# Half of the shared expert moved behind the routed experts, scatters kept in flight, and a new order at the two ends of the attention

## The chip, the cores and the metric

The kernel runs on one core of one Trainium2 chip. The metric is the device time of one execution in microseconds (us); the smaller, the better. The engines are PE (TensorE), DVE (VectorE), ACT (ScalarE), POOL (GpSimd) and SP (SyncE, which here only issues transfers). Each engine works through its own instructions in the order written and waits for the others on semaphores.

## What is computed

A sandwich of a block-sparse attention and a mixture of experts over 2048 tokens of 512 channels, everything in float32:

```
x = x + layernorm(attention(layernorm(x)))     # 16 heads of 32, rope, a mask of 64-token blocks,
                                               # softmax, values, output projection
h = layernorm(x)                               # the feed-forward part
t = rms_norm(h) * w_norm                       # "tokens"
probs = softmax(t @ w_router)                  # 32 experts, the best 4 of each token are kept
buf[e, pos] = t[token]                         # up to 256 places for each expert
y = (silu(buf @ w_gate) * (buf @ w_up)) @ w_down
routed = sum over the 4 experts of weight * y[expert, pos]
shared = sigmoid(t @ w_shared_gate) * ((silu(t @ sw_gate) * (t @ sw_up)) @ sw_down)   # inner width 1408
x = x + layernorm(h + routed + shared)
```

Of the mask one thing matters: with a dilation of one block every earlier block is seen, so the attention is causal in blocks of 64.

## The kernel before, in words

Constants: `T = 2048` tokens, `P = 128`, `NT = 16` tiles of 128 tokens, `QC = 512` tokens in a chunk, `NQ = 4` chunks, `QT = 4` tiles in a chunk, `NG = 4` groups of `HG = 4` heads, `NFS = 11` tiles of 128 of the shared expert's inner width. Products that need float32 accuracy are done in three passes (`PRODUCTS`): each operand is split into a high part (a copy that rounds, on ACT) and a low part (raw minus high, on DVE or POOL), and high*high, high*low and low*high are added up.

The program is a row of stages. Each is a block of one instruction list per engine, and at a block's end all engines meet at a barrier.

1. `project`: layer norm, queries, keys and values.
2. `attention`: 16 blocks (a group of heads by a chunk of queries). Block b has 4, 8, 12 or 16 steps, one for each tile of keys. A step has four score matmuls (line 691), four exponentials on ACT (line 743), four matmuls with the values (line 702). The sums of the exponentials (the denominators) come in two ways: for the steps in the list `added` POOL adds the `probs` tiles up in `sums` (line 654), and one group of matmuls with ones sums the sums (line 717); for the other steps PE sums the step's `probs` itself (line 710). There are six `probs` tiles, so a step's exponentials wait for the values and, where it is in `added`, for POOL's addition of the step six before. The softmax subtracts a true maximum. It is found ahead of time by 640 "units", each a matmul of queries with keys (line 675) and a reduction on DVE (line 782). When the units of a block are through, its maxima are negated, turned by PE (line 682), copied by ACT and written by four transfers into rows of the query tile (line 761); the first score of the block waits for these transfers. `attention_order` writes out in which order units, scores and values stand. In it `BEFORE` is the number of units of later blocks that come ahead of the first score of the first block.
3. `layer_norms`: output projection, layer norms, router logits; ahead of it POOL clears the 32 semaphores of the attention.
4. `route`: softmax, the best four, a place (`slots`) for each token and choice, the split of the first tile of shared weights, and the first gate and up product.
5. `shared_expert`: for each tile f of the inner width, for each chunk c: a gate and up product of 24 matmuls (line 1082), and a down product of 12 (line 1328), each of 512 columns. PE is one gate and up product ahead: it does `gate_and_up` of the next chunk (or, at the last chunk, of the next tile) and then `down` of this one. I call such a pair a round; there are 11 x 4 = 44. DVE does in a round `hidden_full` (line 1387), two additions to `acc` (line 1399), `hidden_lo` (line 1391), two more additions; in the round with c = 1 it then makes the low parts of the next tile's three weights (`split_weights`, line 1383). Beside it POOL scatters token numbers to the experts' places, 64 indirect transfers, each waited for before the next (line 1296); behind the last one the list is loaded and the tokens of the first expert are gathered.
6. `experts`: 32 routed experts.
7. `combine`: POOL gathers the four results of each token (64 indirect transfers, lines 1743 and 1726), DVE adds them to `acc` (line 1774) and takes mean and variance, ACT subtracts the mean, DVE adds `x1` (line 1801), SP stores. PE has nothing to do there.

Of the kernel before, what the change touches and what calls it, by code (L numbers as in the profile page):

```python
# [18 lines left out]
P = 128  # L19
# [24 lines left out]
NFS = FS // P  # L44
FT = [(0, 128), (128, 128), (256, 96)]
# [22 lines left out]
def hold(eng, held):  # L68

    eng.sem_inc(held, 1)  # L70
# [387 lines left out]
def attention_order(steps, units, first_step):  # L458
# [4 lines left out]
    TURN_STEPS, BEFORE = 3, 24  # L463
# [53 lines left out]
def attention(nc, signals, heads_dram, rows_dram, v, first_q, first_k, ctx_dram, ident):  # L517
# [4 lines left out]
    for b, (g, qc) in enumerate(blocks):  # L522
# [11 lines left out]
             for b, (g, qc) in enumerate(blocks)]  # L534
    first_den = [min(set(range(n)) - set(a)) for n, a in zip(steps_in, added)]
# [298 lines left out]
def layer_norms(nc, x_dram, ctx_dram, wo_t, w_norm_row, w_router, w_shared_gate, tokens_dram,  # L834
# [3 lines left out]
    with ExitStack() as ctx:  # L838
# [14 lines left out]
        held = m.sem("c_held")  # L853
        ob, tp, lg = m.ps("c_o", [P, NB, C]), m.ps("c_tp", [P, 2, KC, P]), m.ps("c_lg", [P, 2, 512])
        wo_in, w_in = m.sem("c_wo_in"), m.sem("c_w_in")
        ctx_in, x_in = ([m.sem(f"c_{n}_in{b}") for b in range(NB)] for n in ("ctx", "x"))
        o_ready = m.sem("c_o_ready")
        negmean_done = m.sem("c_negmean_done")
        o_centred_done = m.sem("c_o_centred_done")
        x1_done = m.sem("c_x1_done")  # L860
        x1_kept = m.sem("c_x1_kept")
        h_kept = m.sem("c_h_kept")
        h_done, sq_done = m.sem("c_h_done"), m.sem("c_sq_done")
        stats_done, mv_done = m.sem("c_stats_done"), m.sem("c_mv_done")
        var_ready, rstd_ready = m.sem("c_var_ready"), m.sem("c_rstd_ready")
        xf_done = m.sem("c_xf_done")
        xf_stored = [m.sem(f"c_xf_stored{b}") for b in range(NB)]
        turned = m.sem("c_turned")
        turn_copied = m.sem("c_turn_copied")
        xft_kept = m.sem("c_xft_kept")  # L870
        lg_ready = m.sem("c_lg_ready")
        lg_copied = m.sem("c_lg_copied")
# [214 lines left out]
def route(nc, before_dram, logits, best, slots, shared_gate, loads, splits, xfT, first_split, first_banks):  # L1087
# [6 lines left out]
    with ExitStack() as ctx:  # L1094
# [7 lines left out]
        spare, spare_i = m.sb("r_spare", [P, 1]), m.sb("r_spare_i", [P, 1], I32)  # L1102
        chosen = [m.sb(f"r_chosen{k}", [P, NT, E]) for k in range(K)]
# [9 lines left out]
        before_in, lanes_set = m.sem("r_before_in"), m.sem("r_lanes_set")  # L1113
        shifted, exp_done = m.sem("r_shifted"), m.sem("r_exp_done")
        mask_ready, counted, chain = m.sem("r_mask_ready"), m.sem("r_counted"), m.sem("r_chain")
        loaded, weights_hi, weights_split = m.sem("r_loaded"), m.sem("r_weights_hi"), m.sem("r_weights_split")
# [9 lines left out]
        @block.gpsimd  # L1126
        def _(pool):
            pool.iota(lane_i[:], pattern=[[0, NT], [1, E]], base=0, channel_multiplier=0).then_inc(lanes_set, 1)
            pool.wait_ge(lanes_set, 1)
            pool.iota(spare_i[:], pattern=[[0, 1]], base=SLOTS, channel_multiplier=1).then_inc(lanes_set, 1)  # L1130
            for n, (raw, hi, lo) in enumerate(splits):
                pool.wait_ge(weights_hi, n + 1)
                pool.tensor_tensor(lo, raw, hi, ALU.subtract).then_inc(weights_split, 1)
# [20 lines left out]
        def _(dve):  # L1154
# [7 lines left out]
            dve.wait_ge(lanes_set, 2)  # L1162
# [45 lines left out]
            dve.tensor_scalar(slots[:], slot[:].rearrange("p t k -> p (t k)"), spare[:, 0:1], None, ALU.add)  # L1208
            dve.tensor_tensor(best[:].rearrange("p (t k) -> p t k", k=K), top[:, :, 0:K], fits[:], ALU.mult)
# [11 lines left out]
def shared_expert(nc, sw_gate, sw_up, sw_down, raw, first_split, gp, up, ids_dram, y_dram, xfT, slots,  # L1221
# [7 lines left out]
    with ExitStack() as ctx:  # L1229
# [7 lines left out]
        zero_ids, zero_row = m.sb("s_zero_ids", [P, SLOTS // P + 1], I32), m.sb("s_zero_row", [P, C])  # L1237
        slot4 = m.sb("s_slot4", [P, 2 * K], I32)
        token, step = m.sb("s_token", [P, 2], I32), m.sb("s_step", [P, 2], I32)
        dp = m.ps("s_d", [P, QT, C])  # L1240
        w_in = [m.sem(f"s_w_in{b}") for b in range(2)]
        w_hi, w_split = m.sem("s_w_hi"), m.sem("s_w_split")
        gu_ready, silu_done = m.sem("s_gu_ready"), m.sem("s_silu_done")
        hid_done = m.sem("s_hid_done")
        hid_hi, hid_split = m.sem("s_hid_hi"), m.sem("s_hid_split")
        down_ready = m.sem("s_down_ready")
        down_used = m.sem("s_down_used")
        zeros_set, zeros_in = m.sem("s_zeros_set"), m.sem("s_zeros_in")
        token_set, slot4_set = m.sem("s_token_set"), m.sem("s_slot4_set")
        ids_in, held = m.sem("s_ids_in"), m.sem("s_held")  # L1250
        tables_in, all_scattered = m.sem("s_tables_in"), m.sem("s_all_scattered")
        ids_loaded, ids_copied, xg_in = m.sem("s_ids_loaded"), m.sem("s_ids_copied"), m.sem("s_xg_in")
        block = ctx.enter_context(nc.Block())
        LAST = NFS - 1
        assert NFS % 2 == 1

        @block.sync
        def _(sp):
# [6 lines left out]
            sp.dma_start(ids_dram.rearrange("(p n) o -> p (n o)", p=P), zero_ids[:]).then_inc(zeros_in, 16)  # L1265
# [17 lines left out]
        def _(pool):  # L1283
            pool.iota(token[:], pattern=[[P, 2]], base=0, channel_multiplier=1).then_inc(token_set, 1)
            pool.wait_ge(token_set, 1)
            pool.iota(step[:], pattern=[[0, 2]], base=2 * P, channel_multiplier=0).then_inc(token_set, 1)
            pool.wait_ge(token_set, 2)
            pool.wait_ge(zeros_in, 32)
            with pool.Fori(0, NT // 2) as i:
                pool.tensor_copy(slot4[:], slots[:, ds(i * (2 * K), 2 * K)]).then_inc(slot4_set, 1)  # L1290
                pool.wait_ge(slot4_set, i + 1)
                hold(pool, held)
                for b in range(2):
                    for k in range(K):
                        n = b * K + k
                        pool.indirect_dma_start(  # L1296
                            ids_dram, bass.IndirectOffsetOnAxis(ap=slot4[:, n:n + 1].bitcast(U32), axis=0),
                            token[:, b:b + 1], None).then_inc(ids_in, 16)

                        pool.wait_ge(ids_in, i * (2 * K * 16) + 16 * (n + 1))  # L1300
                        hold(pool, held)
                pool.tensor_tensor(token[:], token[:], step[:], ALU.add).then_inc(token_set, 1)
                pool.wait_ge(token_set, i + 3)
            pool.wait_ge(ids_in, NT * K * 16)
# [11 lines left out]
        def _(pe):  # L1316
            def gate_and_up(f, b, c):
                if c == 0:
                    pe.wait_ge(w_split, f * 3 + 3)
                pe.wait_ge(hid_done, f * NQ + (c + 1))  # L1320
                gate_and_up_products(pe, xfT, c, split[b][0:2], (gp[:, c % 2], up[:, c % 2])).then_inc(gu_ready, 1)

            def down(f, b, c):
                pe.wait_ge(hid_split, f * NQ + (c + 1))
                for t in range(QT):
                    pe.wait_ge(down_used, f * (NQ * QT) + (c * QT + t + 1))
# [5 lines left out]
            def tile(f, b, last=False):  # L1332
                for c in range(NQ):
# [618 lines left out]
```

## Time and profile before

| | us |
|---|---|
| median of 3 runs | 1886.69 |
| lowest and highest of them | 1885.1, 1889.65 |
| the profiled execution, its own time | 1890.24 |
| its span in the profile | 1888.3 |

| engine | busy us | share of the span |
|---|---|---|
| PE | 1587.3 | 84% |
| DVE | 1157.1 | 61% |
| POOL | 987.3 | 52% |
| ACT | 831.1 | 44% |

The span is the time from the first to the last instruction of the profiled execution. Shares are averages over stages with different limits, so they are read stage by stage. A matmul's duration includes its way through the array; matmuls overlap, so the pace is read from the starts of groups.

### The profile page before, as it was taken

What the parts mean: (1) busy time and instruction counts of PE and PEld (TensorE: products, weight loads), DVE (VectorE), ACT (ScalarE), POOL (GpSimd) and SP (SyncE); (2) the same over time, 40 slices, a digit from 0 to 9 for tenths busy, and PEclk for the clock granted to TensorE, in tenths of its full rate; (3) what the DMA queues carried; (4) which work ended last, traced back from release to release, by engine and by line L of the source; (5) the groups of instructions that cost most, each with busy time, mean ns of one, the idle gap of its engine ahead of it and who ended that gap; (6) DMA issues with size and microseconds to landing.
All of it is one profiled execution on the core that took longest, in us unless ns stands there. A gap on an engine that the chain in (4) does not pass through costs nothing. (4 is left out here: it accounts for less than half of the span.)

```text
span 1888.3 us, 26646 instructions
## 1 busy us (share of the span) xinstructions
PE 1587.3 (84%) x8721; PEld 1161.4 (62%) x8722; DVE 1157.1 (61%) x2028; ACT 831.1 (44%) x1629; POOL 987.3 (52%) x656
## 2 busy tenths in 40 slices
PE   6996898889888889479489999999799999999400
PEld 5775444444444443135368888887799999999400
DVE  7876887787687784057665555555555555555366
ACT  5663445555465556223312122121566666666201
POOL 2431166677667758725413211110677777776475
PEclk9998898999999999787589999999999999999755
DMA  4546411240320000052110110200667677776365
GB/s 169 178 157 167 95 43 43 59 97 24 76 60 24 23 12 7 10 177 92 57 41 18 20 30 17 61 27 3 225 231 245 230 247 229 241 235 215 100 197 171
DMA packets 125709, 205.57 MB, mean 109 GB/s; under 512 B 13176, under 2 KB 65656, under 8 KB 125624
## 3 DMA queue, kind: packets, MB, share of 16 engines
q1 hardware_dynamic: 104456, 148.48, 27.0%
q0 software_dynamic: 12288, 33.60, 5.6%
q10 hardware_dynamic: 8896, 22.62, 3.1%
q8 instruction: 37, 0.61, 0.1%
q14 instruction: 32, 0.26, 0.0%
HBM read 157.93 MB, written 46.74 MB: 108 GB/s over the span
## 5 line engine op out<-in xcount | busy, mean ns | idle before, releaser
L743 ACT ACTIVATE probs<-ring 128x512 f32<-128x512 f32 (+3 forms) x640 | 304.2, 540 | 256.8 <-PE ring L691 245.7
L782 DVE TENSOR_REDUCE tops<-ring 128x1 f32<-128x512 f32 (+3 forms) x640 | 348.3, 602 | 109.1 <-PE ring L675 107.2
L654 POOL TENSOR_TENSOR sums<-sums,probs 128x2048 f32<-128x2048 f32 (+3 forms) x96 | 361.7, 3768 | 44.6 <-ACT probs L743 33.4
L691 PE MATMUL ring<-q_stack,k_stack 114*128 114x512 f32 (+1 forms) x480 | 184.4, 403 | 12.8 <-DVE tops L782 8.0
L675 PE MATMUL ring<-k_stack,q_stack 112*128 112x512 f32 (+2 forms) x480 | 175.4, 390 | 17.7 <-DVE tops L782 15.8
L1296 POOL DMA_INDIRECT ids_scratch<-s_token,s_slot x64 | 64.4, 1006 | 211.3 <-DMA ids_scratch<-s_token,s_slot 204.8
L691 PEld LDWEIGHTS ring<-q_stack,k_stack 114*128 114x128 f32 x480 | 91.1, 194 | 126.6 <-ACT probs L743 49.6
L702 PE MATMUL pv<-probs,v 128*32 128x512 f32 (+3 forms) x1280 | 160.0, 574 | 4.9 <-ACT probs L743 4.3
L1550 PE MATMUL e_gu<-e_xgT,e_wg 128*128 128x256 f32 (+1 forms) x1152 | 152.1, 282 | 6.0 <-POOL e_wu L1515 6.0
L1515 POOL TENSOR_TENSOR e_wu<-e_wu_raw,e_wu 128x704 fp32r<-128x704 f32 x64 | 108.0, 1708 | 90.3 <-ACT e_wu L1592 90.3
L1550 PE MATMUL e_gu<-e_xgT,e_wu 128*128 128x256 f32 (+1 forms) x1152 | 150.9, 280 | 0.0
L1550 PEld LDWEIGHTS e_gu<-e_xgT,e_wg 128*128 128x128 f32 (+1 forms) x1152 | 144.5, 181 | 9.0 <-issue 6.3
L1561 PE MATMUL e_d<-e_wd,e_hid 128*128 128x512 f32 (+1 forms) x576 | 142.3, 400 | 2.4 <-DVE e_hid L1673 2.4
L1550 PEld LDWEIGHTS e_gu<-e_xgT,e_wu 128*128 128x128 f32 (+1 forms) x1152 | 141.4, 180 | 0.0
L1082 PE MATMUL s_g<-xfT,s_wg 128*128 128x512 f32 x528 | 134.2, 403 | 6.8 <-DVEq L1374 6.8
L1355 ACT ACTIVATE s_silu<-s_g 128x512 f32<-128x512 f32 x44 | 26.3, 599 | 251.8 <-PE s_u L1082 251.8
L1387 DVE TENSOR_TENSOR s_hid_full<-s_u,s_silu 128x512 f32<-128x512 f32 x44 | 30.5, 692 | 174.1 <-ACT s_silu L1355 174.1
L654 POOL TENSOR_TENSOR sums<-probs 128x2048 f32<-128x2048 f32 x12 | 54.9, 4575 | 157.2 <-ACT probs L743 97.9
L1519 POOL TENSOR_TENSOR e_wd<-e_wd_raw,e_wd 128x512 fp32r<-128x512 f32 (+1 forms) x96 | 133.8, 1420 | 0.0
L1082 PE MATMUL s_u<-xfT,s_wu 128*128 128x512 f32 x528 | 130.5, 395 | 0.0
L1660 DVE TENSOR_TENSOR e_wg<-e_wg_raw,e_wg 128x704 fp32r<-128x704 f32 x64 | 55.8, 913 | 118.9 <-ACT e_wg L1592 118.9
L1328 PE MATMUL s_d<-s_wd,s_hid 128*128 128x512 f32 x528 | 127.8, 391 | 0.6 <-DVE s_hid L1391 0.6
(187 smaller groups left out, 2881.2 us busy)
## 6 DMA issues: line engine op xcount, KB each, us to landing
e_wg_raw<-in_w_gate SPq DMA_DIRECT2D x32, 704.0 KB, 4.3
e_wu_raw<-in_w_up SPq DMA_DIRECT2D x32, 704.0 KB, 5.7
y_scratch<-e_y ACTq DMA_DIRECT2D x32, 512.0 KB, 6.3
e_wd_raw<-in_w_down SPq DMA_DIRECT2D x31, 512.0 KB, 4.8
k_stack<-k_scratch SPq DMA_DIRECT2D x42, 256.0 KB
q_stack<-q_scratch SPq DMA_DIRECT2D x36, 256.0 KB, 4.7
q_scratch<-a_hilo SPq DMA_DIRECT2D x32, 256.0 KB, 2.5
k_scratch<-a_hilo SPq DMA_DIRECT2D x32, 256.0 KB, 2.4
```

The source lines that it names most:

```text
L654: pool.tensor_tensor(sums[:, :, q0:QC], so_far[:, :, q0:QC], probs[s % PROBS][:, :, q0:QC], ALU.add)\
L675: pe.matmul(out[:, 0:w], qst[qc][0:M_ROWS, j, qt % QT * P:(qt % QT + 1) * P], kst[g % 2][kc][0:M_ROWS, j, 0:w], start=True, stop=True).the ...
L691: pe.matmul(out[:, q0:QC], kst[g % 2][kt // QT][0:S_ROWS, j, kt % QT * P:(kt % QT + 1) * P], qst[qc][0:S_ROWS, j, q0:QC], start=True, stop ...
L702: last = pe.matmul(pv[j * D:(j + 1) * D, q0:QC], v[:, kt, g * P + j * D:g * P + (j + 1) * D], probs[s % PROBS][:, j, q0:QC], start=(i == 0 ...
L743: act.activation(probs[s % PROBS][:, j, q0:QC], ring[bank_of["scores", s, j]][:, q0:QC], ACT.Exp, scale=scale).then_inc(exp_done, 1)
L782: dve.tensor_reduce(tops[:, blocks[b][0] % 2, qt, j, kc:kc + 1], ring[bank_of["max", n]][:, 0:w], AX.X, ALU.max).then_inc(max_done, 1)
L1082: last = pe.matmul(bank, w[:, of_w, k], xfT[:, of_x, k, chunk * QC:(chunk + 1) * QC], start=(k == 0 and part == 0), stop=(k == KC - 1 and ...
L1328: last = pe.matmul(dp[:, t], hid[:, c % 2, of_h, t * P:(t + 1) * P], wd[b][:, of_w], start=(part == 0), stop=(part == 2))
L1515: pool.tensor_tensor(lo, raw, hi, ALU.subtract).then_inc(up_split, 1)
L1519: pool.tensor_tensor(lo, raw, hi, ALU.subtract).then_inc(down_split, 1)
L1550: last = pe.matmul(gu[0:w, n, s], weights[b][:, of_w, k, f0:f0 + w], xgT[:, of_x, k], start=(k == 0 and part == 0), stop=(k == KC - 1 and ...
L1561: last = pe.matmul(dp[:, t], hid[0:w, of_h, n, t * P:(t + 1) * P], wd[b][0:w, of_w, n], start=(n == 0 and part == 0), stop=(n == NF - 1 an ...
```

## The change

- The shared expert is split by tokens. `shared_expert` does the chunks 0 and 1 (`SHARED_FIRST = 2`), 22 rounds. A new function `finish_tokens`, in the place of `combine`, does the chunks 2 and 3, another 22 rounds, together with all that `combine` did. It loads the tokens of these chunks anew, turns and splits them, and loads and splits all shared weights a second time; there POOL makes the low parts.
- In `shared_expert` the low parts of the next tile's weights are made in two portions, gate and up behind the additions of chunk 0, down behind those of chunk 1; PE's gate and up product waits for the first two alone (`f * 3 + 2`).
- The scatter has eight transfers in flight (`SCATTERS = 8`), each on a semaphore of its own. Tokens that don't fit go to rows of their own; for that `route` computes `places` beside `slots`, with five small operations on DVE (128 x 64) and one on POOL.
- The attention's 32 semaphores are no longer cleared between attention and layer norms; those and the ones of the layer norms and of `route`, 75 in all, are cleared by POOL ahead of its scatter.
- `BEFORE` is 0 instead of 24.
- In the attention's last block the steps from 10 on are no longer in `added`: POOL has 7 additions there instead of 12, and PE sums the other steps itself.

```diff
+SHARED_FIRST, SCATTERS = 2, 8
...
-    TURN_STEPS, BEFORE = 3, 24
+    TURN_STEPS, BEFORE = 3, 0
...
+    added[-1] = [i for i in added[-1] if i < steps_in[-1] - QT - 2]
...  route, DVE
+            dve.tensor_copy(column[:], column_i[:])
...
+            c.link(dve.tensor_scalar(tile_of[:], fits[:], -1.0, 1.0, ALU.mult, ALU.add))
+            c.link(dve.tensor_tensor(tile_of[:], tile_of[:], column[:], ALU.mult))
+            c.link(dve.tensor_tensor(tile_of[:], tile_of[:], slot[:], ALU.add))
+            dve.tensor_scalar(places[:], tile_of[:].rearrange("p t k -> p (t k)"), spare[:, 0:1], None, ALU.add)
...  shared_expert, POOL
-                        pool.wait_ge(ids_in, i * (2 * K * 16) + 16 * (n + 1))
+            for n in range(NT * K):
+                if n >= SCATTERS:
+                    pool.wait_ge(ids_in[n % SCATTERS], 16 * (n // SCATTERS))
+                    hold(pool, held)
+                pool.indirect_dma_start(
+                    ids_dram, bass.IndirectOffsetOnAxis(ap=places[:, n:n + 1].bitcast(U32), axis=0),
+                    token[:, n // K:n // K + 1], None).then_inc(ids_in[n % SCATTERS], 16)
...  shared_expert, PE
                 if c == 0:
+                    pe.wait_ge(w_split, f * 3 + 2)
+                pe.wait_ge(hid_done, f * NC + (c + 1))
...  shared_expert, DVE (ACT's high parts are portioned the same way, behind hidden(f, c))
-                    if c == 1 and not last:
-                        split_weights(1 - b, f + 1)
+                    if not last:
+                        split_weights(1 - b, f + 1, slice(2 * c, 2 + c))
...  finish_tokens
+    CHUNKS = range(SHARED_FIRST, NQ)
+    NC = len(CHUNKS)
+    N = NFS * NC
+    XB, YB, OB, CB = 4, 3, 4, 2
+    adds_at = {1 + t * (N - 4) // (NT - 1): t for t in range(NT)}
+    ready_at = {**{t: s + 1 for s, t in adds_at.items() if t < AT0},
+                **{AT0 + j: N - NC + j // QT for j in range(TILES)}}
...  finish_tokens, POOL
+            weights_lo(0, slice(0, 3))
+            t = k = 0
+            for n in range(N):
+                if n // NC + 1 < NFS:
+                    weights_lo(n // NC + 1, (slice(0, 2), slice(2, 3))[n % NC])
+                while k < NT and ready_at[turn[k]] < n:
+                    deviation(k)
+                    k += 1
+                while t < NT and (t < YB or adds_at.get(n - 1) == t - YB):
+                    gather(t)
+                    t += 1
...  finish_tokens, PE
+            for j in range(TILES):
+                turn_tokens(j)
+            gate_and_up(0)
+            for n in range(N):
+                if n + 1 < N:
+                    gate_and_up(n + 1)
+                down(n)
...  finish_tokens, DVE
+            for n in range(N):
+                if n + 1 < N:
+                    hidden_full(n + 1)
+                accumulate(n, range(0, QT // 2))
+                if n + 1 < N:
+                    hidden_lo(n + 1)
+                accumulate(n, range(QT // 2, QT))
+                if n in adds_at:
+                    add_experts(adds_at[n], range(K))
+                while done < k and ready_at[turn[done]] + 1 < n:
+                    result(done)
+                    done += 1
+                while k < NT and ready_at[turn[k]] == n:
+                    moments(k)
+                    k += 1
```

PE at the start of the attention, behind the units of block 0 and the turned maxima. `L675` is a unit, `L691` a score matmul, `L682` the turn. Before:

```order
L675 MATMUL ring<-k_stack_first,q_stack 128x512 x4
L682 MATMUL ring<-ident,negmax_spread 128x128 x4
L675 MATMUL ring<-k_stack_1,q_stack 128x128 x4
L675 MATMUL ring<-k_stack_first,q_stack 128x512 x4
L675 MATMUL ring<-k_stack_1,q_stack 128x256 x4
L675 MATMUL ring<-k_stack_first,q_stack 128x512 x4
L675 MATMUL ring<-k_stack_1,q_stack 128x384 x4
L691 MATMUL ring<-q_stack_first,k_stack_first 128x512
```

The same place on PE in the changed kernel (its lines 677, 684 and 693 are 675, 682 and 691 of before):

```order
L677 MATMUL ring<-k_stack_first,q_stack 128x512 x4
L684 MATMUL ring<-ident,negmax_spread 128x128 x4
L693 MATMUL ring<-q_stack_first,k_stack_first 128x512
L677 MATMUL ring<-k_stack_1,q_stack 128x128 x4
L677 MATMUL ring<-k_stack_first,q_stack 128x512 x4
L677 MATMUL ring<-k_stack_1,q_stack 128x256
L693 MATMUL ring<-q_stack_first,k_stack_first 128x512
```

Twenty units have moved from ahead of the first score to behind it, between the scores of the first step; from step 1 on the two orders are the same.

DVE in `shared_expert`, in the round with chunk 0 of a tile; behind its four additions to `acc` stand, before (the next row is the next chunk's product of silu and up):

```order
L1399 SCALAR_TENSOR_TENSOR acc<-s_d,shared_gate,acc 128x512 [waits s_down_ready]
L1386 REGISTER_ALU
L1387 TENSOR_TENSOR s_hid_full<-s_u,s_silu 128x512 [waits s_silu_done]
L1397 REGISTER_ALU
L1399 SCALAR_TENSOR_TENSOR acc<-s_d,shared_gate,acc 128x512 [waits s_down_ready]
```

and in the changed kernel:

```order
L1400 SCALAR_TENSOR_TENSOR acc<-s_d,shared_gate,acc 128x512 [waits s_down_ready]
L1383 ISA
L1384 TENSOR_TENSOR s_wg<-s_wg_raw,s_wg 128x512 [waits s_w_hi]
L1383 REGISTER_ALU
L1384 TENSOR_TENSOR s_wu<-s_wu_raw,s_wu 128x512 [waits s_w_hi]
L1387 ISA
L1388 TENSOR_TENSOR s_hid_full<-s_u,s_silu 128x512 [waits s_silu_done]
```

The low parts of the next tile's gate and up weights now stand here. On PE the gate and up product that reads them stands behind the down product of chunk 0, since a tile has only two chunks; before, two more pairs of products stood between.

POOL in the last stage of the changed kernel, behind the first weights: low parts of the weights (`L1792`), reciprocal deviations (`L1798`) and gathers of the experts' results (`L1784`) share one queue.

```order
L1792 TENSOR_TENSOR g_wu1<-g_wu_raw1,g_wu1 128x512 [waits a_turned]
L1784 DMA g_y0<-y_scratch,slots 128x512 x4
L1784 DMA g_y1<-y_scratch,slots 128x512 x4
L1784 DMA g_y2<-y_scratch,slots 128x512 x4
L1792 TENSOR_TENSOR g_wd1<-g_wd_raw1,g_wd1 128x512 [waits a_turned]
L1792 TENSOR_TENSOR g_wg0<-g_wg_raw0,g_wg0 128x512 [waits a_turned]
L1792 TENSOR_TENSOR g_wu0<-g_wu_raw0,g_wu0 128x512 [waits a_turned]
L1784 DMA g_y0<-y_scratch,slots 128x512 [waits a_heads_out1]
L1784 DMA g_y0<-y_scratch,slots 128x512 x3
L1792 TENSOR_TENSOR g_wd0<-g_wd_raw0,g_wd0 128x512 [waits a_turned]
L1798 TENSOR_TENSOR g_rstd<-g_veps,neg_half 128x1 [waits a_v_copied]
```

The semaphores bear names of the first stage there, since the ids are used again; `a_heads_out1` is `y_added`, which DVE raises. Before, POOL had the gathers and deviations alone in this place.

## Rows read from the trace of the kernel before

**Rows 1.** Windows: us, busy PE, PEld, DVE, ACT, POOL (x count), clock, DMA share, GB/s.
```profile
959.50:1326.10 366.60, 364.52 (x1560) 294.05 (x1560) 191.51 (x296) 75.73 (x123) 71.47 (x85) 0.99 0.12 28
1326.10:1773.20 447.10, 434.86 (x3136) 408.15 (x3136) 227.80 (x320) 277.00 (x544) 305.25 (x253) 0.99 0.68 224
1773.20:1888.30 115.10, 0.00 (x0) 0.00 (x0) 68.44 (x144) 10.68 (x16) 76.69 (x88) 0.50 0.61 182
```

**Rows 2.** The page's group of the scatter: count, busy us, mean ns, idle before.
```profile
L1296 POOL DMA_INDIRECT ids_scratch<-s_token,s_slot x64 | 64.4, 1006 | 211.3 <-DMA ids_scratch<-s_token,s_slot 204.8
```

**Rows 3.** Timeline, first scores of steps 0 and 4: start us, duration us, idle before.
```profile
198.64 0.79 PE L691 MATMUL ring<-q_stack_first,k_stack_first 114*128 114x512 f32 x1 [3.90 <-DMA q_stack_first<-max_rows]
...
216.84 0.50 PE L691 MATMUL ring<-q_stack,k_stack_first 114*128 114x512 f32 x1
```

**Rows 4.** Windows, DVE's maxima (line 782) alone, up to and behind the first score.
```profile
185.80:198.00 12.20, 11.34 (x24) 0.78 1.04 202
198.00:217.00 19.00, 14.16 (x27) 0.83 0.12 27
```

**Rows 5.** Timeline, end of the attention.
```profile
747.86 45.11 POOL L654 TENSOR_TENSOR sums<-sums,probs 128x2048 f32<-128x2048 f32 x11
...
776.36 0.79 ACT L743 ACTIVATE probs<-ring 128x128 f32<-128x128 f32 x4 [3.44 <-POOL sums L654]
...
793.02 1.94 PE L717 MATMUL den<-sums,ones_d 128*32 128x512 f32 x8 [15.17 <-POOL sums L654]
```

**Rows 6.** Timeline, one round of the shared expert, with the split of the weights.
```profile
1276.79 2.90 PE L1328 MATMUL s_d<-s_wd,s_hid 128*128 128x512 f32 x12
1276.99 0.60 ACT L1355 ACTIVATE s_silu<-s_g 128x512 f32<-128x512 f32 x1 [4.80 <-PE s_u L1082]
...
1279.31 2.75 PEld L1082 LDWEIGHTS s_g<-xfT,s_wg 128*128 128x128 f32 x12
...
1280.14 1.41 DVE L1399 SCALAR_TENSOR_TENSOR acc<-s_d,shared_gate,acc 128x512 f32<-128x512 f32 x2
1282.06 0.69 DVE L1383 TENSOR_TENSOR s_wu<-s_wu_raw,s_wu 128x512 fp32r<-128x512 f32 x1
...
1285.33 0.60 ACT L1355 ACTIVATE s_silu<-s_g 128x512 f32<-128x512 f32 x1 [6.36 <-PE s_u L1082]
```

**Rows 7.** Timeline, two waits of PE in the attention.
```profile
336.16 1.12 PE L682 MATMUL ring<-ident,negmax_spread 128*128 128x128 f32 x4 [3.73 <-DVE tops L782]
...
729.87 0.83 PE L682 MATMUL ring<-ident,negmax_spread 128*128 128x128 f32 x4 [3.51 <-DVE negmax_spread L798]
```

**Rows 8.** Windows of 1 us, PE alone, at two such waits: busy, clock.
```profile
332.00:333.00 1.00, 0.43 (x2) 1.00 0.00 0
340.00:341.00 1.00, 1.00 (x5) 0.50 0.03 8
341.00:342.00 1.00, 1.00 (x5) 0.98 0.00 0
...
733.00:734.00 1.00, 1.00 (x10) 0.72 0.03 8
```

**Rows 9.** Timeline, first shared weights in `route`, and the ends of `combine`.
```profile
936.64 0.62 ACT L1142 CAST s_wg<-s_wg_raw 128x512 fp32r<-128x512 f32 x1 [5.53 <-DMA s_wd_raw<-in_sw_down]
...
938.70 4.56 DVE L1182 TENSOR_TENSOR r_chosen<-r_lane,r_expert 128x512 f32<-128x512 f32 x4
939.79 1.72 POOL L1133 TENSOR_TENSOR s_wd<-s_wd_raw,s_wd 128x512 fp32r<-128x512 f32 x1
...
1882.82 1.41 DVE L1801 SCALAR_TENSOR_TENSOR f_out<-f_centred,f_rstd,x 128x512 f32<-128x512 f32 x2 [0.44 <-POOL f_rstd L1735]
```

**Rows 10.** Groups by line in `combine`, 1773 to 1889 us.
```profile
L1726 POOL DMA_INDIRECT f_y<-y_scratch,f_slot x56 | 58.2, 1039 | 20.7 <-issue 14.9 <-POOL f_slot L1720 5.8
L1774 DVE SCALAR_TENSOR_TENSOR f_total<-f_y,best,f_total 128x512 f32<-128x512 f32 x48 | 32.5, 746 | 0.0
...
L1781 DVE BATCH_NORM_STATS2 f_stats<-f_total 128x6 f32<-128x512 f32 x16 | 10.2, 682 | 0.0
```

More of the change, by code:

```diff
@@ L1402, in tile @@
             def tile(f, b, last=False):
-                for c in range(NQ):
-                    following = (f, c + 1) if c < NQ - 1 else None if last else (f + 1, 0)
+                for c in range(NC):
+                    following = (f, c + 1) if c < NC - 1 else None if last else (f + 1, 0)
                     if following:
@@ new lines, in finish_tokens @@
+        split = [[m.sb(f"g_wg{b}", [P, 2, KC, P], F32R), m.sb(f"g_wu{b}", [P, 2, KC, P], F32R),
+                  m.sb(f"g_wd{b}", [P, 2, C], F32R)] for b in range(2)]
+        xT = m.sb("g_xT", [P, 2, KC, NC * QC], F32R)
+        silu, hid_full = m.sb("g_silu", [P, 2, QC]), m.sb("g_hid_full", [P, 2, QC])
+        hid = m.sb("g_hid", [P, 2, 2, QC], F32R)
+        yk = [m.sb(f"g_y{b}", [P, K, C]) for b in range(YB)]
+        centred, o = m.sb("g_centred", [P, CB, C]), m.sb("g_tokens_out", [P, OB, C])
@@ new lines, in weights_lo, with deviation @@
+            def weights_lo(f, which):
+                for n, (of_raw, of_split) in list(enumerate(zip(raw[f % 2], split[f % 2])))[which]:
+                    pool.wait_ge(w_hi, f * 3 + n + 1)
+                    hold(pool, held)
+                    pool.tensor_tensor(of_split[:, 1], of_raw[:], of_split[:, 0], ALU.subtract).then_inc(w_split, 1)
+            def deviation(k):
+                t = turn[k]
+                pool.wait_ge(var_ready, k + 1)
+                hold(pool, held)
+                pool.tensor_tensor(rstd[:, t:t + 1], veps[:, t:t + 1], neg_half[:], ALU.pow).then_inc(rstd_ready, 1)
@@ new lines, in accumulate @@
+            def accumulate(n, tiles):
+                for t in tiles:
+                    at = AT0 + n % NC * QT + t
+                    dve.wait_ge(down_ready, n * QT + t + 1)
+                    await_write(at)
+                    acc_t = acc[:, at * C:(at + 1) * C]
+                    dve.scalar_tensor_tensor(out=acc_t, in0=dp[:, t], scalar=shared_gate[:, at:at + 1], in1=acc_t,
+                                             op0=ALU.mult, op1=ALU.add).then_inc(down_used, 1)
+                    written[at] = (down_used, n * QT + t + 1)
@@ new lines, in result @@
+            def result(k):
+                t = turn[k]
+                dve.wait_ge(rstd_ready, k + 1)
+                dve.wait_ge(centred_done, k + 1)
+                if k >= OB:
+                    dve.wait_ge(out_stored[k % OB], 16 * (k // OB))
+                dve.scalar_tensor_tensor(out=o[:, k % OB], in0=centred[:, k % CB], scalar=rstd[:, t:t + 1],
+                                         in1=x1[:, t * C:(t + 1) * C], op0=ALU.mult, op1=ALU.add).then_inc(out_ready, 1)
+            for j in range(TILES):
+                tokens_lo(j)
@@ L1835, in sandwich @@
+            assert k == NT
+            while done < NT:
+                result(done)
+                done += 1
 def sandwich(nc, a, out):
@@ L1856, in sandwich @@
             signals.free()
-            attention_signals.clear()
         x1, acc = m.sb("x1", [P, NT * C]), m.sb("acc", [P, NT * C])
```

464 lines of the change are left out of this document (258 added, 206 removed).

## The prediction

> **What bounds the kernel now.** I read the windows by stage first. In the shared expert PE is busy 364.5 of 366.6 us at full clock; in the experts 434.9 of 447.1; in `combine` not at all for 115.1 us, in which DVE works 68.4 us and POOL 76.7 us [rows 1]. So PE bounds the two long stages, and POOL's gathers (about 1.04 us each, with 0.3 us between) bound the last [rows 10]. The page's group of the scatter shows 64 transfers, each waited for, 276 us in all, but that lies beside PE's work and sets no end [rows 2]. Then I read the timeline where the change cuts: the attention's first score, which waits for the transfer of the maxima until 198.64 [rows 3]; its end, where PE waits 15.17 us for POOL's additions [rows 5]; and a round of the shared expert, 8.34 us from silu to silu (1276.99 to 1285.33), which is 36 matmuls of 512 columns [rows 6]. The span is 1888.3 us, the profiled execution's own time 1890.24, the median of the runs 1886.69. I work in the span and take the difference over to the median.
>
> **Start of the attention, +7.5.** Twenty units leave a time in which the first score waits for its transfer anyway. DVE spent 11.34 us on 24 units there, 0.47 each, so some 9 us on the twenty. They now stand between the scores of step 0. The stretch to step 4's first score took 18.2 us (198.64 to 216.84) with 14.16 us of maxima on DVE [rows 3, 4]. With 9 more, DVE has 23 of work and some 2.5 us of starts and turns around it, so 25.7: +7.5. Bounds: +5 if all present gaps are filled, +9 if none is. The transfer itself waits on nothing that moved. Steps behind have the same order and only shift.
>
> **End of the attention, -14.5.** POOL's eleven additions last from 747.86 to 792.97, full ones about 4.5 us [rows 5]. Now six follow the first, ending near 775.3. The last step's exponentials wait for an addition (776.36) that stays, so they don't move; then come the last values, four small matmuls and the sum of the sums, 1.94 us. It ends near 780.4 instead of 794.96. The added sums of steps 10 and 12 to 15 cost PE some 4 us, in its gaps ahead of 776. Bounds -12 and -15. The semaphore clears that go are worth nothing: the next stage's PE waits for transfers. The 75 clears now delay POOL's scatter, which has room (below).
>
> **Route, +1.3.** Five operations of 128x64 at the end of DVE's chain; nothing of that size in the rows shown, so an estimate from a third of a 0.69 us full one. Bounds 0.5 to 2.
>
> **First half of the shared expert, -126.5.** 22 rounds fewer: 22 x 8.34 = -183.5. But a new wait comes. PE starts its next gate and up product 2.52 us behind the start of the down product (1276.79 to 1279.31). DVE's last addition of the round ends at 1281.55, and two low parts behind it end at 1282.75 [rows 6]. Before, these were needed two rounds later. Now, with two chunks, the product at 1279.31 would be the one that reads them. So PE waits 3.45 us once a tile, ten times: +35. ACT's high parts are early and don't matter; DVE's place in the queue does. Queued behind the wait on PE is the down product of chunk 1, so nothing is hidden.
>
> The clock adds to it. The wait of 3.73 us that ended at 336.16 was followed by half clock (1.2 GHz) until 341.0, though PE had been at full clock ahead of it; behind another wait of like length, which ended at 729.87, the half clock lasted until 733.6 [rows 7, 8]. So 3.7 to 4.9 us of work ran at half speed, which loses 1.9 to 2.4 us. I take 2.2 for each of the ten waits: +22. Bounds: 0 if 3.45 us is just too short, 28 at most.
>
> The scatter: 64 transfers at 1.3 us of POOL make 83 us, with eight in flight no wait, ended near 1055, and the stage ends 240 us after it began. Hidden, with over 100 us to spare; even at today's 276 us it would be nearly through.
>
> **Last stage, 226 instead of 115, +111.** Start: eight token tiles and the first weights are loaded. In `route` ACT began 4.8 us behind the last of six loads, and the second low part on POOL ended 3.2 us later (939.8) [rows 9]. Issues of 3.1 us, landing 5, 3.2 for the split: PE begins its rounds 11.6 us into the stage. Then 22 x 8.34 = 183.5, and 2.5 for the clock from cold.
> Stalls within: POOL's queue holds 33 subtractions, 64 gathers and 16 deviations, 45 + 85 + 10 = 140 of 183 us, but a gather waits for DVE's additions three tiles before, and the weights stand behind the gather. DVE has in a round 3.9 us of the shared expert's work (4.8 from the last up matmul, of which 0.8 waits), 3.1 for four additions in a chain, 1.1 moments, 0.7 result, so 8.8, against 8.34; in rounds 2 to 11 nearly all of it [rows 6, 10]. And POOL's subtractions hold DVE up: four products that take 0.69 apart took 4.56 together, 1.8 too much, while POOL subtracted [rows 9]. With 1.1 a round for that, DVE falls some 9 us behind by round 10, of which a slack of 2 is free. I take +7. Bounds 0 and 20.
> Tail behind the last up matmul: 4.8 for DVE's round, then four moments (4.4), four additions (2.8), four moments (4.4), eight results with two buffers between DVE and ACT (6.5), and 4.1 from the last result to the end, as now (1884.2 to 1888.3) [rows 9]: 27. Two down products of 2.8 are in the 183.5 already, so +21.4. Bounds 17 and 26. Sum: 11.6 + 183.5 + 2.5 + 7 + 21.4 = 226.
>
> The Trainium skill ("SBUF — State Buffer", Who interferes with whom) says that a DVE operation with two SBUF inputs and a GpSimd operation that reads SBUF take turns on one port pair, the second waiting for the whole of the first. The 4.56 us agree. By that rule each of the 33 subtractions could hold DVE for its whole length, which is the third rival.
>
> **Sum.** +7.5 - 14.5 + 1.3 - 126.5 + 111 = -21. Span 1867, median 1886.7 - 21.2 = 1865.5.
>
> **Rivals.**
> 1. *The waits stay but the clock holds.* No 22 us, so 1843. For it: 3.45 is the shortest of the waits read, and the stage is dense else. Against: the two waits read, hardly longer, both had half clock behind them. 0.2.
> 2. *The change does not make PE wait*: the split is ready in time and the halves cost what they cost now. Then -57 more: 1808. Against it stands DVE's order, which is read off the program; only faster rounds on DVE could do it. 0.05.
> 3. *DVE and POOL bound the last stage; slower than before.* If each subtraction holds DVE its full 1.3 us, or more (1.72 was seen), DVE has 3.9 + 3.1 + 1.1 + 0.7 + 2.3 = 11 us in a full round; ten such rounds are 27 behind, and the gathers, late in turn, hold back the weights behind them, some 15 more; half clock behind each of five waits adds 10. 52 instead of 7: 1910. It turns slower than before from 28 us of stalls in the last stage. For it: one queue holds three kinds of work, and each waits for DVE. Against: DVE's rounds 12 to 19 are light, and additions from PSUM don't take the port. 0.12.
> 4. *My forecast*, all terms within their bounds: 0.63.
>
> **Range.** My case alone spans 1850 to 1882 (start 5 to 9, clock 17 to 28, stalls 2 to 15, tail 17 to 26). With the first rival and part of the third it is 1840 to 1888. The second and most of the third are left out. No change is what lies within 0.2% (3.8 us) of 1886.7, about what a measurement of this kernel can tell. Faster: all of 1, 2 and nearly all of 4, 0.83. Same: the upper edge of 4 and the lower of 3, 0.07. Slower: 0.1.
>
> **What would show it.** The first score of step 4 near 224 instead of 216.8. POOL's last addition near 783, den's sum of sums near 788 (both 7.5 later than computed above). In the shared expert: waits of PE for DVE's `s_wu` of 3.4 us, ten times, with a granted clock of 0.5 behind them, and a stage of 240 us. The scatter's end over 100 us ahead of the stage's. In the last stage: PE from 11 or 12 us on, rounds of 8.34 with a few longer ones in rounds 4 to 11 whose wait is for POOL's `g_wg` or `g_wu`, and 27 us of DVE alone. Wrong it would be if PE's clock stays full behind the ten waits, if the rounds of the last stage are longer throughout, or if DVE's split doesn't hold PE.

## The result, and the profile after

The changed kernel takes 1876.18 us (median of 17 runs, 1871.3 to 1882.19), the kernel before 1885.74 (17 runs beside them). The ratio is 0.9947, with a 95% interval of 0.9936 to 0.9958: faster by 0.5%, 10 us, where 21 were forecast. The profiled execution took 1873.84 us, its span is 1872.1. The stages, by the same windows as in [rows 1] (busy us of PE, PEld, DVE, ACT, POOL with counts, then PE's granted clock, DMA share, GB/s):

```profile
171.30:792.90 621.60, 539.98 (x3080) 274.06 (x3080) 433.38 (x770) 319.89 (x672) 400.76 (x104) 0.92 0.21 48
...
953.70:1188.40 234.70, 200.66 (x768) 157.78 (x769) 105.06 (x164) 48.90 (x79) 66.13 (x68) 0.90 0.16 43
1188.40:1635.70 447.30, 434.98 (x3136) 408.22 (x3136) 227.69 (x320) 277.23 (x544) 305.25 (x253) 0.99 0.68 224
1635.70:1872.10 236.40, 194.37 (x824) 156.12 (x824) 189.59 (x284) 59.45 (x101) 118.43 (x113) 0.93 0.44 135
```

In the first half of the shared expert the clock fell from 0.99 to 0.90 and 34 of 234.7 us are idle. The last stage is no longer without PE, but 42 of its 236.4 us are.

Two profiles of one kernel differ in their spans by 3 to 7 us, so I set the means of all profiles with the same code in a stage against each other (the experiments below gave them; two of before):

| stage | before | after | change | forecast |
|---|---|---|---|---|
| attention | 626.3 | 619.9 (8 profiles, 617.1 to 621.7) | -6.4 | -7.0 |
| route | 30.8 | 32.5 | +1.7 | +1.3 |
| first shared half | 366.2 | 236.6 (9, 234.6 to 237.9) | -129.6 | -126.5 |
| experts | 447.1 | 447.3 | +0.2 | 0 |
| last stage | 114.9 | 237.2 (5, 235.9 to 238.6) | +122.3 | +111 |

They sum to -12, against the 10 us of the medians. The forecast is off by 11 us in one stage, the last.

PE's waits from the shared expert on (us in all, times, the longest):

```profile
PE s_g L1084 <- DVE s_wu L1384: 31.9, 10, 3.2
PE g_d L1846 <- DVE g_hid L1921: 10.9, 6, 2.7
...
PE g_g L1084 <- POOL g_wu L1792: 7.4, 5, 2.2
```

The first row is the forecast wait, ten times. The other two are the last stage's stalls, two kinds of them (one of the six for `g_hid`, 0.61 us, comes behind the last up product). PE's timeline there (start us, duration):

```profile
1647.64 2.98 PE L1084 MATMUL g_g<-g_xT,g_wg 128*128 128x512 f32 x12
...
1714.13 3.06 PE L1846 MATMUL g_d<-g_wd,g_hid 128*128 128x512 f32 x12 [2.75 <-DVE g_hid L1921]
1718.73 3.01 PE L1084 MATMUL g_g<-g_xT,g_wg 128*128 128x512 f32 x12 [1.54 <-POOL g_wu L1792]
...
1739.89 4.55 PE L1084 MATMUL g_g<-g_xT,g_wg 128*128 128x512 f32 x12 [2.18 <-POOL g_wu L1792]
1744.28 2.91 PE L1084 MATMUL g_u<-g_xT,g_wu 128*128 128x512 f32 x12
```

It starts 11.9 us into the stage. From the first group to the end of the last up product (1846.6) it needs 199.0 us. There are 64 groups, which follow each other undisturbed at 2.72 us: 174.1. So 24.7 us went into stalls and half clock (two groups took 4.55 and 4.61 instead of 2.88), of which 17.7 are waits; 7 were forecast.

What DVE and POOL do just then, first DVE, then POOL:

```profile
1714.00 1.40 DVE L1930 SCALAR_TENSOR_TENSOR acc<-g_d,shared_gate,acc 128x512 f32<-128x512 f32 x2
1715.32 5.50 DVE L1939 SCALAR_TENSOR_TENSOR acc<-g_y,best,acc 128x512 f32<-128x512 f32 x4
...
1731.47 1.40 DVE L1930 SCALAR_TENSOR_TENSOR acc<-g_d,shared_gate,acc 128x512 f32<-128x512 f32 x2
```

```profile
1716.18 1.29 POOL L1792 TENSOR_TENSOR g_wg<-g_wg_raw,g_wg 128x512 fp32r<-128x512 f32 x1
1717.41 1.26 POOL L1792 TENSOR_TENSOR g_wu<-g_wu_raw,g_wu 128x512 fp32r<-128x512 f32 x1
```

Four additions of experts' results, both operands in SBUF, take 3.1 us when POOL is quiet. Here they took 5.50, 2.4 more, while POOL ran two subtractions of 2.5 us together. Over the stage:

```profile
L1939 DVE SCALAR_TENSOR_TENSOR acc<-g_y,best,acc 128x512 f32<-128x512 f32 x64 | 71.3, 1114 | 1.9
...
L1930 DVE SCALAR_TENSOR_TENSOR acc<-g_d,shared_gate,acc 128x512 f32<-128x512 f32 x88 | 61.6, 742 | 0.0
...
L1917 DVE TENSOR_TENSOR g_hid_full<-g_u,g_silu 128x512 f32<-128x512 f32 x22 | 15.1, 689 | 30.0 <-ACT g_silu L1872 30.0
```

The experts' additions took 1114 ns, 746 before [rows 10]; that is 23 us over 64. Those that read PSUM kept their 742. DVE also waits 30.0 us for silu, fifteen times. Seven of these waits, 20.3 us, stand ahead of and behind the rounds in which DVE is late. The other eight, 1.21 or 1.22 us each and 9.7 in all, stand in those rounds, and they are not waits for PE. One of them, first on ACT, then on DVE:

```profile
1710.23 0.73 ACT L1881 ACTIVATE g_centred<-acc,g_negmean 128x512 f32<-128x512 f32 x1 [8.10 <-DVE g_negmean L1951]
1710.87 0.58 ACT L1872 ACTIVATE g_silu<-g_g 128x512 f32<-128x512 f32 x1
```

```profile
1711.47 0.69 DVE L1917 TENSOR_TENSOR g_hid_full<-g_u,g_silu 128x512 f32<-128x512 f32 x1 [1.21 <-ACT g_silu L1872]
```

ACT's silu stands in its queue behind the subtraction of a mean (`g_centred`), and that waits for the mean that DVE has just made. So DVE waits for its own result, by way of ACT.

### The profile page after: what moved, and what is told of

It is laid out like the page before. It is cut to its first block and busy times, and to the rows that moved or that the text cites. A ratio compares the mean times of both kernels' runs of the same rounds, so it can differ in the third digit from the quotient of the medians.

```text
span 1872.1 us, 26470 instructions
## 1 busy us (share of the span) xinstructions
PE 1623.3 (87%) x8793; PEld 1183.1 (63%) x8794; DVE 1188.9 (64%) x2041; ACT 853.7 (46%) x1670; POOL 1008.4 (54%) x660
## 5 line engine op out<-in xcount | busy, mean ns | idle before, releaser
L656 POOL TENSOR_TENSOR sums<-sums,probs 128x2048 f32<-128x2048 f32 (+3 forms) x91 | 345.8, 3800 | 41.9 <-ACT probs L745 31.4
L1674 DVE TENSOR_TENSOR e_hid<-e_hid_full,e_hid 128x256 fp32r<-128x256 f32 (+1 forms) x96 | 98.2, 1023 | 45.4 <-ACT e_hid L1614 45.4
L1562 PEld LDWEIGHTS e_d<-e_wd,e_hid 128*128 128x128 f32 (+1 forms) x576 | 105.9, 188 | 25.7 <-DVE e_hid L1674 2.7
L1084 PE MATMUL s_g<-xfT,s_wg 128*128 128x512 f32 x264 | 87.8, 495 | 38.4 <-DVE s_wu L1384 31.9
L677 PEld LDWEIGHTS ring<-k_stack,q_stack 112*128 112x128 f32 x480 | 92.3, 195 | 43.3 <-DVE tops L784 30.7
L1084 PEld LDWEIGHTS s_g<-xfT,s_wg 128*128 128x128 f32 x264 | 63.9, 247 | 59.0 <-issue 36.3
L1388 DVE TENSOR_TENSOR s_hid_full<-s_u,s_silu 128x512 f32<-128x512 f32 x22 | 15.2, 692 | 128.5 <-ACT s_silu L1358 128.5
```

Source lines behind the costliest of these rows:

```text
L656: pool.tensor_tensor(sums[:, :, q0:QC], so_far[:, :, q0:QC], probs[s % PROBS][:, :, q0:QC], ALU.add)\
L677: pe.matmul(out[:, 0:w], qst[qc][0:M_ROWS, j, qt % QT * P:(qt % QT + 1) * P], kst[g % 2][kc][0:M_ROWS, j, 0:w], start=True, stop=True).the ...
L1084: last = pe.matmul(bank, w[:, of_w, k], xfT[:, of_x, k, chunk * QC:(chunk + 1) * QC], start=(k == 0 and part == 0), stop=(k == KC - 1 and ...
L1562: last = pe.matmul(dp[:, t], hid[0:w, of_h, n, t * P:(t + 1) * P], wd[b][0:w, of_w, n], start=(n == 0 and part == 0), stop=(n == NF - 1 an ...
L1674: dve.tensor_tensor(hid[0:w, 1, n], hid_full[0:w, n], hid[0:w, 0, n], ALU.subtract).then_inc(hid_split, 1)
```

## The experiments

All are edits of the changed kernel, except b1. Ratios are to the kernel before, run beside them on the same chip.

**a1, the changed kernel again.**

> The changed kernel once more, for a second profile. The spans of the two profiled executions differ by 16.2 us, the medians of many runs by 9.6, so stages must vary from run to run. If the variation is in the stages around (experts, attention), those will have moved by several us and the shared stage (234.7 us) and the last (236.4 us) will be within 1 us of the first profile. If it is in the last stage (its stalls are a chain of late steps), that stage will be off by over 3 us. Ratio to the kernel before: 0.995.

1873.59 us, 0.9937 (0.9923 to 0.9950). Its stages: attention 618.6, shared half 234.6, experts 447.3, last 235.9. What varied was the attention; the last stage's stalls came again, 24.3 us by the same count, and so did the eight waits of 1.21 us. They are no accident of one run.

**a2, the split ahead of the hidden product** (DVE, `shared_expert`).

```diff
+                    if c == 0 and not last:
+                        split_weights(1 - b, f + 1, slice(0, 2))
                     if following:
                         hidden_full(*following)
...
-                    if not last:
-                        split_weights(1 - b, f + 1, slice(2 * c, 2 + c))
+                    if c == 1 and not last:
+                        split_weights(1 - b, f + 1, slice(2, 3))
```

> In the first shared half DVE makes the low parts of the next tile's gate and up weights ahead of the product of chunk 1, where it is idle, not behind the additions of chunk 0. Theory A (PE waits for DVE's place in the queue, and the half clock behind is caused by the wait): the ten waits of 3.2 us go and the clock stays full, so the stage falls from 234.7 to 185 us, by 33 for the waits and 17 for the clock; 1826 us in all, ratio 0.969. Rival B (the clock falls for another reason, such as the load of the stage): only the 33 us go, 1843. Rival C (the wait moves to ACT's high parts or to the loads): under 10 us go.

1823.06 us, 0.9670 (0.9657 to 0.9683), 50.5 less than a1. The window of the stage:

```profile
952.10:1134.60 182.50, 180.31 (x768) 145.38 (x769) 105.11 (x164) 48.91 (x79) 68.81 (x68) 0.99 0.21 56
```

PE is busy in 180.3 of 182.5 us with the same 768 matmuls, at clock 0.99. So DVE's place in the queue made the waits, and the waits made the clock fall: 54.1 us in all, against the mean of 236.6. Ten gaps of 3.35 (3.19 idle, and 0.16 by which the groups else overlap) account for 33.5, and half clock for the other 20. Theory A holds. The experts' stage took 449.0 us here, and in c2 too, against 447.3 or 447.4 in every other profile of the changed code; no run says why.

**a3, POOL's subtractions cut down** (last stage). From the third tile on they work on 2 of 512 columns, and the rest is left out.

```diff
+                    at = (slice(None), slice(0, 2)) if n == 2 else (slice(None), 0, slice(0, 2))
+                    if f < 2:
                         pool.tensor_tensor(of_split[:, 1], of_raw[:], of_split[:, 0], ALU.subtract).then_inc(w_split, 1)
+                    else:
+                        pool.tensor_tensor(of_split[:, 1][at], of_raw[at], of_split[:, 0][at], ALU.subtract)\
+                            .then_inc(w_split, 1)
```

> In the last stage POOL's low parts of the weights from the third tile on are cut to 2 of 512 columns (the rest is left out; the places keep older values), so that POOL takes almost no time and no access from DVE; waits and order are as they were. Theory A (POOL's subtractions hold DVE's additions up, which makes the hidden states late): DVE's additions of the experts' results fall from a mean of 1114 ns to 750, the last stage from 236.4 to some 215 us, 1856 in all, ratio 0.984. Rival B (the weight loads, queued on SP behind the stores of results, are late): the stage falls only by what POOL's own time is on the path, 5 x 2.6 = 13 at most, and the waits for DVE's hidden states stay.

1855.94 us, 0.9842 (0.9827 to 0.9857). The stage, and DVE's additions in it:

```profile
1632.30:1848.50 216.20, 188.60 (x824) 152.70 (x824) 166.27 (x284) 59.27 (x101) 94.28 (x113) 0.95 0.49 147
```

```profile
L1944 DVE SCALAR_TENSOR_TENSOR acc<-g_y,best,acc 128x512 f32<-128x512 f32 x64 | 49.2, 769 | 1.9
```

216.2 instead of 236.4, additions of 769 ns, stalls of 5.0 us: theory A as expected. The eight waits for silu behind `g_centred` are still there (1.21 or 1.22 us each), so alone they cost little; what they cost beside the subtractions this run doesn't tell.

**a4, the weight loads two rounds earlier** (SP, last stage). In the changed kernel they stand behind the stores of results, which wait for DVE: between the loads of two tiles 34 us went by, where a tile is 16.3 us of PE's work:

```profile
1675.15 0.37 SPq L1751 DMA_DIRECT2D g_wg_raw<-in_sw_gate  x1
...
1709.10 0.36 SPq L1755 DMA_DIRECT2D out<-g_tokens_out  x1
1709.50 0.43 SPq L1751 DMA_DIRECT2D g_wg_raw<-in_sw_gate  x1
```

```diff
+            load_weights(2)
...
-                if n % NC == 1 and n // NC + 2 < NFS:
-                    load_weights(n // NC + 2)
+                if n % NC == 1 and n // NC + 3 < NFS:
+                    load_weights(n // NC + 3)
```

> In the last stage SP issues the loads of each tile's weights two rounds earlier in its order, ahead of the stores that wait for DVE's results. Rival B (loads late behind stores): the five waits of PE for POOL's g_wu (7.4 us idle, some 9 with starts and clock) go, and the last stage falls by 9 to 12 us, ratio 0.990. Theory A alone (DVE held up by POOL): the waits for POOL shrink, those for DVE's hidden states grow by as much, under 3 us in all.

1872.96 us, 0.9922 (0.9907 to 0.9937), not told apart from a1. The stage takes 234.5:

```profile
PE g_d L1847 <- DVE g_hid L1922: 12.8, 7, 2.8
...
PE g_g L1084 <- POOL g_wu L1793: 3.5, 3, 1.5
```

The wait for POOL halves (7.4 to 3.5), the one for DVE grows (10.9 to 12.8). The late loads were a consequence of a late DVE; rival B falls.

**b1, the kernel before again.**

> The kernel before once more, for a second profile. Its profiled execution took 1890.24 us where the median of all its runs is 1885.7. If the surplus of 4.5 us is a lasting property of one stage, the same stage lengths come again within 1 us; if it is variation, it will sit in the attention (628.6 us then), since the changed kernel's attention has varied from 617.1 to 621.7 us over five profiles while project, experts and route kept within 1.7 us.

1883.37 us. Attention 624.0 instead of 628.6, layer norms 127.6 instead of 128.5, the shared expert 365.8 instead of 366.6, the rest within 0.5. The surplus sat mostly in the attention, as expected.

**b2, POOL's subtractions tied to DVE's PSUM additions.**

```diff
                     pool.wait_ge(w_hi, f * 3 + n + 1)
+                    if f:
+                        pool.wait_ge(*((hid_split, 2 * f - 1), (hid_done, 2 * f), (hid_split, 2 * f))[n])
```

> In the last stage POOL's low parts of the weights are made to start when DVE turns to its additions from PSUM: gate behind the hidden low part, up behind the next hidden product, down behind the next hidden low part. No work is left out. Theory A1 (a subtraction of POOL holds DVE's additions of the experts' results for its whole length, and leaves DVE's additions from PSUM alone): those additions fall from 1114 ns to under 850, the stage from 236 to 218 to 224 us; ratio 0.985. Rival (no such tie to what DVE is doing, or the gated subtractions come too late for PE): no gain or a loss of up to 10 us.

1878.79 us, 0.9956 (0.9938 to 0.9975), the stage 238.7. A miss. DVE's additions did fall, to 871 ns, but PE now waited for the gated subtractions:

```profile
PE g_g L1084 <- POOL g_wu L1794: 12.5, 9, 4.2
```

The profile names DVE's hidden states only once as what PE waited for, 0.61 us (one wait of 3.38 us has no releaser in it). The mechanism shows again, the remedy doesn't work: the ties brought back the other wait.

**b3, the low parts on DVE** (last stage): `weights_lo` moves from POOL to DVE, ahead of `hidden_full(n + 1)`.

> In the last stage DVE makes the low parts of the weights, ahead of each hidden product where it waits for ACT, and POOL only gathers. DVE gets 33 x 0.69 = 23 us more work, and loses the 23 us by which POOL held its additions up. Theory A2 (DVE's load in the full rounds sets the stalls, whatever it is made of): no gain, 232 to 240 us for the stage. Rival (the subtractions fit into the 30 us in which DVE waits for silu, so the load there is free): the stage falls to 215 to 222 us, ratio 0.985.

1865.53 us, 0.9886 (0.9860 to 0.9913), the stage 230.5. The additions took 749 ns, but PE began 19.0 us into the stage: POOL, with nothing ahead of its gathers, sent twelve at once, and the last token tiles came late. In between the two theories, and disturbed by that.

**b4, BEFORE at 24.**

```diff
-    TURN_STEPS, BEFORE = 3, 0
+    TURN_STEPS, BEFORE = 3, 24
```

> The changed kernel with BEFORE back at 24, so that twenty units stand again ahead of the first score. By the term of the prediction (+7.5, bounds 5 and 9) this gives 7.5 us back: the first score of step 4 at 217 instead of 225, the attention 613 us instead of 620, ratio 0.990 against 0.994. Rival (the units between the scores fill gaps that stand open later anyway, and the end of the attention absorbs the shift): under 2 us, ratio 0.993.

1865.57 us, 0.9873 (0.9847 to 0.9900). The attention takes 612.9 us. Step 4's first score, first in the changed kernel, then here:

```profile
228.05 0.50 PE L693 MATMUL ring<-q_stack,k_stack_first 114*128 114x512 f32 x1
```

```profile
216.59 0.50 PE L693 MATMUL ring<-q_stack,k_stack_first 114*128 114x512 f32 x1
```

`BEFORE = 0` costs 11.5 us at this place, 7.0 in the stage against the mean of the others, and 8 to 11 in whole times. At this place that is 4 us more than forecast. In the changed kernel the wait ahead of the first score is 11.42 us instead of 3.90 [rows 3]. The half clock behind it is not new (granted 0.64 from 198 to 206, and 0.59 both before and in b4). New is a second one, behind the units of step 0:

```profile
206.00:215.00 9.00, 7.19 (x19) 3.11 (x18) 8.90 (x20) 2.07 (x4) 0.00 (x0) 0.95 0.00 0
215.00:220.30 5.30, 5.30 (x22) 1.81 (x22) 2.26 (x4) 1.08 (x2) 0.00 (x0) 0.50 0.02 6
```

From 206 to 215 DVE is the bound (8.90 of 9.0), and PE idles in small gaps. In the next 5.3 us PE works at 0.50. In b4 the same stretch ran at full clock:

```profile
206.00:217.00 11.00, 10.44 (x77) 5.66 (x78) 8.49 (x18) 3.47 (x11) 0.00 (x0) 1.00 0.01 4
```

By estimate the second half clock costs half of 5.3, 2.6 of the 4 us; no run changes it alone.

**c1, low parts on DVE, and the start mended.** b3, a4, and POOL's first gather waits for the last token tile to be turned.

```diff
+            pool.wait_ge(turned, TILES)
+            hold(pool, held)
             t = k = 0
```

> The kernel with the low parts on DVE in the last stage (230.5 us there), and two edits more: POOL holds its gathers back until all eight token tiles are turned, and SP issues the weight loads two rounds earlier. In the run without them PE began its rounds 19.0 us into the stage instead of 11.9, behind token tiles whose loads shared the transfer engines with the early gathers, and it waited 7.6 us for DVE's low parts, which stood behind late loads. Theory A3 (both are side effects of the order and not of the work): the start is back at 12 us and most of the waits go, so the stage takes 217 to 221 us, ratio 0.983. Rival (DVE's load is the bound): the start comes back, but the waits of PE grow by as much, 226 to 231 us.

1864.98 us, 0.9889 (0.9855 to 0.9923). The stage:

```profile
1637.40:1861.10 223.70, 191.83 (x824) 156.80 (x824) 185.33 (x317) 59.41 (x101) 75.42 (x80) 0.93 0.45 142
```

223.7, between A3 (217 to 221) and the rival (226 to 231). The start came back to 11.9 us; four waits for DVE's low parts remained, 7.6 us as in b3. So the start was an effect of order. The waits are DVE's load: the loads were early here, and ahead of the longest wait (3.40 us, until 1716.15) DVE went from its moments straight to the low parts. Neither theory holds as it stands. In whole times it can't be told from b3: the runs of c1 spread over 12 us, and the gain of 7 us is read in the stage alone.

**c2, all together**: a2, b4 and c1.

> All in one: the early split in the first shared half (-50), BEFORE at 24 (-8), and the last stage with low parts on DVE, gathers held back and loads early (-16 if theory A3 holds). From 1875 us: 1801 us, ratio 0.955. If the parts only shift waits to each other: above 1815.

1798.53 us (1797.52 to 1804.93), 0.9542 (0.9517 to 0.9567), 4.6% under the kernel before; forecast 1801. Attention 608.5 (612.9 in b4, which has the same code in it), shared half 182.5, last stage 223.2: the parts add up and don't take from each other.

**c3, the additions of the last block back**: the line `added[-1] = ...` taken out.

> The changed kernel with POOL's twelve additions in the last block back. By the term of the prediction (-14.5, bounds -12 and -15) this costs 14.5 us: the attention takes 634 us instead of 620, the sum of sums waits 15 us for POOL, ratio 1.002. Rival (the saved time went to PE, which sums five steps more itself): under 8 us.

1891.81 us, 1.0027 (1.0012 to 1.0043), 16 to 18 more than the changed kernel and a1. In this profile, of a run 4.7 us above the median, the attention takes 641.1 us, 21 above the mean. The wait of 15 us is there again, 12 us later than in [rows 5], which is what `BEFORE` put ahead:

```profile
805.10 1.94 PE L718 MATMUL den<-sums,ones_d 128*32 128x512 f32 x8 [15.18 <-POOL sums L655]
```

## Why the prediction was right and wrong

- **Sign and range right, size wrong**: 0.5% instead of 1.1%.
- **Start of the attention, +7.5 forecast, 7 to 11 measured** (b4 and c2; beyond the upper bound of 9 at step 4). The sum had DVE's work and the gaps, and left out the second half clock, behind the stretch in which DVE is the bound.
- **End of the attention, -14.5 forecast, -16 to -18 measured in whole times** (c3), a little beyond the bound. The two errors cancel, by luck: -6.4 against -7.0.
- **Route** as forecast. **Scatter** as forecast: the last transfer was issued at 1045.1, 143 us ahead of the stage's end.
- **First shared half, right in each part.** Ten waits for `s_wu`, 3.19 us idle each (3.45 forecast, counted from the weight load); a2 puts waits and clock together at 54 us, 57 forecast. Rivals 1 and 2 are out: 1 wanted a held clock, 2 no wait.
- **Last stage, the step that failed: the stalls, +7 with bounds of 0 and 20, were 24.7, because DVE fell 18.7 us behind by round 10 and not 9.** Start 11.9 (11.6 forecast), 25.5 us behind the last up product (27), 66 groups at 2.72 us instead of 8.34 a round, 179.5 instead of 183.5, and almost no cold start. These were 7.5 us better than forecast in sum; the stalls, 17.7 more than forecast, ate that and 10 besides.

What was wrong in that step is DVE's time in a full round. DVE's hidden product of round 2 started at 1667.61, that of round 10 at 1751.55: 83.9 us for eight rounds, where PE needs 65.3. That is 18.7 behind; in round 13 it is 27.1, the most.

| eight rounds of DVE, us | forecast | measured |
|---|---|---|
| its own work | 70.4 | 63.7 |
| additions held by POOL's subtractions | 8.8 | 12.9 |
| silu behind `g_centred`, six waits of 1.21 | 0 | 7.3 |

Two terms were too small. The forecast gave DVE 1.1 us a round for the subtractions, and 23 us over all 22 rounds is just that, but the full rounds come first and got more: seven groups of four additions took 34.6 us there instead of 21.7 (up to 6.70 for one group). And it had no term for the way of DVE's own mean through ACT to the next silu. Besides, the sum was not carried through: 8.8 + 1.1 against 8.34 gives 12 behind over these eight rounds, not 9, and so some 10 for the stalls.

PE had some lead: three long groups of additions (6.70, 4.22 and 5.52, together 7.1 too long) passed before it waited for a hidden state for the first time, at 1702.94. From then on a late round stops it, five times up to the last up product, 1.37 to 2.75 us each. The five waits for `g_wu` follow from the late rounds in two ways. Subtractions stand in POOL's queue behind a deviation that waits for DVE, and its gathers (so the first, which ended at 1695.81); and results come late, and with them SP's stores and the loads behind them. a4 shows that this second kind of wait is a consequence, and a3 that both go with the subtractions (20.2 of the stage's 236.4 us). That the way through ACT made a part of the stalls is read from the rows and not shown: no run moves `g_centred` in ACT's queue, and in a3 it stayed, with 5.0 us of stalls left.

So the third rival, given 0.12, had the mechanism ("each subtraction holds DVE its full 1.3 us") and twice the size: 33 subtractions, 43 us, but only those that meet the experts' additions count, 23. The rule of the Trainium skill ("SBUF — State Buffer", Who interferes with whom) that was quoted for it, that a DVE operation with two SBUF inputs contends with a GpSimd one that reads SBUF, is borne out here by the additions with both operands in SBUF, 769 ns with the subtractions cut down and 1114 with them.

## What to carry to other kernels

Where one engine works a step ahead of another, a load has to be added up round by round along the queues, and over the heavy rounds that come first: a light round later doesn't give back what PE has lost. Follow each engine's order too; here DVE waited for ACT, and ACT for DVE. Put work that an engine owes to another where it is idle, ahead of its own wait: two portions of a split moved by a few rows gave 50 us. And where POOL's elementwise work reads SBUF beside a busy DVE, price it as DVE's time too, for the operations of DVE that have both inputs in SBUF.

## What the runs showed of the hardware

- Ten waits of PE of the same 3.19 us cost differently: the group of 12 matmuls behind them took 4.61 or 5.48 us, mostly in turn (once 4.34), instead of 2.96, and behind one wait 3.06, the clock never falling. In a1 it was the same wait, the third, and in a3 and b4 none. Shorter waits did it too: in the last stage the group behind a wait of 2.18 took 4.55, behind one of 2.74 it took 4.61, and behind one of 2.75 only 3.06. What makes the difference is open.
- One of DVE's additions with both operands in SBUF took 4.34 us, the longest; its group, 6.70 us, is the one beside which POOL did three subtractions in a row (1673.82 to 1677.59).
- DVE's additions from PSUM took 742 ns with POOL's subtractions beside them, and 743 in the shared expert of the kernel before, where POOL issued nothing but the scatter.
- 12 matmuls of the same form followed each other in 2.72 us in the last stage, and in 2.80 (gate and up) in the first half, both at full clock. Not tested; it made 4 us of the forecast's error.
